# Gated cross-attention and expert feed-forward: attention by head pairs with scores laid out by keys

## What was changed

The hardware loops are gone; every engine's list is written out and sorted by planned times, with one head pair as the unit (32 pairs), and a feed-forward chunk as 0.224 units. In a pair, both heads stay where the projection put them, in the two 64-row halves of the partitions, and no copies to stacks are made. Each pair has a first pass of scores by queries, from the high parts alone, from which DVE takes the row maxima; the maxima are turned to a row (four small matmuls and a copy), and that row is the first term of a second pass of scores, by keys, whose exponential is already the transposed matrix that weighs the values. The keys are summed by POOL (two additions of 1024 columns) and a matmul with ones; the reciprocals are taken once for four pairs, spread to 64 rows each by DMA, and the output of a pair is multiplied by them on POOL. The 64-row matmuls stand in two stretches of each unit. The last two blocks' late work (output projection, second layernorm, routing) is placed among the feed-forward chunks. The loads are split by block, and their preparation is placed among the first pairs.

```diff
-SCHED = {
- "pe": {"Q": 0.042, "K": 0.141, "S0": 1.748, "S1": 2.107, "S2": 2.554, "S3": 2.721, "T0": 2.965, "T1": 3.345,
...
+PE_TURN = {"c": [(8, -4.14)], "w": [(8 * NBLK, -4.035), (8 * NBLK, -4.03)], "b": [(8 * NBLK, -2.02)], "x": [(8, -2.14)],
+           "Q": [(1, -1.28)], "K": [(1, -1.08)], "V": [(1, -1.34)],
+           "M": [(1, -0.82), (1, -0.65), (1, -0.54), (1, -0.52)], "N": [(1, -0.3)],
+           "S": [(1, 0.0), (1, 0.09), (1, 0.37)], "A": [(1, 1.2), (1, 1.52), (1, 1.6)],
+           "P": [(2, 2.29)], "O": [(4, 8.86)], "Z": [(8, 14.86)], "L": [(8, 17.86)], "G": [(8, 18.86)]}
...
+FPE_TURN = {"G": 0.0, "U": 0.3, "P": -0.8, "R": 3.9, "D": 3.6, "Z": 17.5}
...
-                    for part in range(2):
-                        ins = nc.tensor.matmul(bank[:, 0:T], q_st[:, h % SLOTS, c * P:(c + 1) * P],
-                                               k_st[:, h % SLOTS, part * KPART + at:part * KPART + at + T],
-                                               start=(part == 0), stop=(part == 1))
-                    ins.then_inc(att["scored"], 1)
...
-                    for t in range(TC):
-                        ins = nc.tensor.transpose(bank_t[n % NTB][:, t * P:(t + 1) * P],
-                                                  probs[:, n % PSLOT, t * P:(t + 1) * P], ident[:, :])
...
+                def scores(n):
...
+                    for hh in range(2):
+                        rows = slice(hh * DK, (hh + 1) * DK)
+                        ins = nc.tensor.matmul(bank[:, hh, 0:T], q_of(gp, 0)[rows, c * P:(c + 1) * P],
+                                               k_high(gp)[rows, at:at + T], start=True, stop=True)
...
+                def shifts(gp):
...
+                    for c in range(CH):
+                        ins = nc.tensor.matmul(bank[0:DK + 1, c * P:(c + 1) * P], nmax[:, gp % 2, c:c + DK + 1], ident_r[:, :],
+                                               start=True, stop=True)
...
+                def scores_t(n):
...
+                    for hh in range(2):
+                        nc.tensor.matmul(bank[:, hh, :], top_row[heads[hh], :], shift[heads[hh], gp % 2, :], start=True, stop=False)
+                    if j == 0:
+                        for k, (ks, qs) in enumerate(((0, 0), (0, 1), (1, 0))):
+                            for hh, rows in enumerate(heads):
+                                ins = nc.tensor.matmul(bank[:, hh, :], mem_k[rows, p, ks, :], q_of(gp, qs)[rows, :],
+                                                       start=False, stop=(k == 2))
...
+                                for hh, rows in enumerate(heads):
+                                    ins = nc.tensor.matmul(bank[:, hh, cols], keys[rows, :], q_of(gp, qs)[rows, cols],
+                                                           start=False, stop=(bb == BB - 1 and k == 2))
...
+                def sum_keys(dd):
...
+                        for i in range(4):
+                            ins = nc.tensor.matmul(bank_s[PART * i:PART * (i + 1), :], ones_half[:, dd % 2, :],
+                                                   part[:, i // 2, i % 2, :], start=(dd % 2 == 0),
+                                                   stop=(dd % 2 == 1 and k == len(keys) - 1))
...
+                    nc.scalar.activation(probs[:, gp % PSLOT, j, :, :], double_of("S", n)[:, :, :], ACT.Exp).then_inc(att["exped"], 1)
...
+                    nc.vector.tensor_reduce(nmax[:, gp % 2, c:c + DK + 1:DK], double_of("M", n)[:, :, 0:T], axis=AX.X, op=ALU.max,
+                                            negate=True).then_inc(att["maxed"], 1)
...
+                    nc.vector.reciprocal(recip[:, k * w:(k + 1) * w], bank_s[:, k * w:(k + 1) * w]).then_inc(att["recip_done"], 1)
...
-                        nc.gpsimd.tensor_tensor(probs[:, j, :], probs[:, j, :], rsum[:, j:j + 1].to_broadcast([P, T]),
-                                                ALU.mult).then_inc(att["normed"], 1)
...
+                        nc.gpsimd.tensor_tensor(total, at[:, 0], at[:, 1], ALU.add).then_inc(att["summed1"], 1)
...
+                        nc.gpsimd.tensor_tensor(total, total, at[:, 2], ALU.add).then_inc(att["summed"], 1)
...
+                    nc.gpsimd.tensor_tensor(o, o, r_bc[:, gp % RSLOT, :], ALU.mult).then_inc(att["normed"], 1)
...
+                    nc.gpsimd.tensor_tensor(oT[:, gp % GRP, 1, :], o_raw[:, gp % OSLOT, :], oT[:, gp % GRP, 0, :].bitcast(F32),
+                                            ALU.subtract).then_inc(att["o_lo"], 1)
```

More of the change, by code:

```diff
@@ L51 @@
 QSCALE = DK ** -0.5
-PSLOT = 8
-SLOTS = 4
+PART = 32
+SAME = PART // 2
 KW = S + MEM + S
[L55 to L59, removed]
-SCHED = {
[10 rows of a table removed]
[L86 to L131, removed]
@@ L140 @@
[L140 to L148, removed]
-    tasks = []
[L151 to L157, removed]
+PSLOT = 2
@@ new lines, with turns @@
+FIRST_ACT = {("u", 0): -4.9, ("u", 1): -4.85, ("b", 0): -4.8, ("c", 0): -4.5, ("x", 0): -4.4, ("w", 0): -4.3, ("w", 1): -4.2,
+             ("u", 2): -3.9, ("u", 3): -0.3, ("t", 0): 0.25}
+FIRST_DVE = {("s", 0): -4.9, ("u", 0): -4.8, ("n", 0): -4.7, ("c", 0): -4.5, ("x", 0): -4.4, ("w", 0): -4.3, ("w", 1): -4.2,
+             ("V", 0): -0.57}
+FIRST_POOL = {("r", 0): -4.8, ("u", 0): -4.7, ("u", 1): -1.4, ("u", 2): -0.4}
+def turns(table, ffn, first, late, own=(), last=()):
+    tasks = []
+    for kind, entries in table.items():
+        n = dict(own).get(kind, UNITS[kind])
+        for sub, (every, at) in enumerate(entries):
+            tasks += [(every * i + at, kind, i * len(entries) + sub) for i in range(n // len(entries))]
+    for kind, at in ffn.items():
+        for blk in range(NBLK):
+            early = NSH if blk == NBLK - 1 and kind in "RN" else 0
+            tasks += [(F0 + FT * (blk * NJ + u + at - early), "f" + kind, blk * FUNITS[kind] + u) for u in range(FUNITS[kind])]
+    tasks = [(F0 + FT * late[kind, n] if (kind, n) in late else first.get((kind, n), t), kind, n) for t, kind, n in tasks]
+    tasks += last
+    return [(kind, unit) for _, kind, unit in sorted(tasks)]
@@ L245, in flamingo_block @@
[L245 to L252, removed]
-            bank = banks[j % 7][:, :]
-            return d, bank.rearrange("p (h m) -> p h m", h=4) if NBLK <= j < NBLK + NMK else bank
@@ L457, in late_events @@
-        def late_events(name):
-            if name in ("route", "combined"):
-                return TURN[name]
-            return late(*MADE[name]) if name in MADE else 0
-        assert late(dve_turn, "H") == 4 and late(act_turn, "X") == 1
-        assert not any(late(t, "QKVB") for t in (pe_turn, act_turn, dve_turn))
-        def waiter(eng, blk):
-            def done(name, i, each=1):
-                eng.wait_ge(att[name], (blk + LEAD) * TURN[name] + (i + 1) * each)
-            return done
@@ new lines, in k_low, with block @@
+        def k_low(gp):
+            return qk[:, gp % 2, 2 * BLK + KW:]
+        def block(blk):
+            return slice(blk * BLK, (blk + 1) * BLK)
+        double = [es.enter_context(nc.psum_tensor(f"double{i}", [P, 2, BLK], F32)) for i in range(3)]
+        single = [double[2][:, i, :] for i in range(2)]
+        bank_o = es.enter_context(nc.psum_tensor("bank_o", [P, BLK], F32))
+        bank_s = es.enter_context(nc.psum_tensor("bank_s", [P, BLK], F32))
+        bank_g = [double[0][:, i, :] for i in range(2)]
@@ new lines, in flamingo_block @@
+        bank_u = [double[1][:, i, :] for i in range(2)]
+        bank_d, bank_c, bank_z = bank_o, single[0], single[1]
+        loads = sems("x_in0 x_in1 x_in2 x_in3 c_in0 c_in1 c_in2 c_in3 wq_in wk_in wv_in mk_in mv_in wo_in bias_in gate_in "
+                     "gain_in ident_in bv_in bo_in misc_in gu_in cleared tanh_done identr_done identb_done pad_done "
+                     "c_tr c_hi c_lo x_tr x_hi x_lo mk_tr mk_hi mk_lo small_tr small_copied w_hi wq_lo w_lo "
+                     "rows_set stat1 aggr1 var1 rstd1 ln1")
@@ new lines, in flamingo_block, with after @@
+        r_in = [att["r_in0"], att["r_in1"]]
+        def after(eng, sem, n, each=1):
+            if n >= 0:
+                eng.wait_ge(sem, (n + 1) * each)
+        pe_turn = turns(PE_TURN, FPE_TURN, FIRST_PE, LATE_PE)
+        S_DOUBLE, M_DOUBLE = (0, 1, 0), (2, 1, 2, 1)
+        SINGLE = {"c": 0, "x": 1, "V": 0, "Q": 1, "K": 0, "b": 1}
+        FIRST = {("c", 0), ("b", 0), ("x", 0)}
+        TAIL = {("O", NGRP - 2), ("O", NGRP - 1), ("Z", NBLK - 1), ("L", NBLK - 2), ("L", NBLK - 1),
+                ("G", NBLK - 2), ("G", NBLK - 1)}
@@ new lines, in last_on, with take_single, take_double @@
+        def last_on(bank, kind, n):
+            at = on_bank[bank].index((kind, n))
+            return on_bank[bank][at - 1:at]
+        def take_single(eng, kind, n):
+            for job in last_on(banks_of(kind, n)[0], kind, n):
+                left(eng, *job)
+            if (kind, n) == ("O", NGRP - 2):
+                after(eng, att["recip_done"], RECIPS * NGRP - 1)
+            return single_of(kind, n)
```

(160 more changed lines are left out.)

1415 lines of the change are left out of this document (711 added, 704 removed), and 13 rows, old and new, of tables (DVE_TURN, SCHED).

## The program it belongs to

```python
q = (layernorm(x) @ wq + bq)                      # heads of 64
k = concat(ctx @ wk + bk, mk);  v = concat(ctx @ wv + bv, mv)      # 384 keys
attn = softmax(q @ k.T / sqrt(64), axis=-1)
x = x + tanh(g_xattn) * ((attn @ v) @ wo + bo)
h = layernorm(x)
scores = softmax(h @ gate_w.T); top 2 of 8, renormalised, times 2.5 -> combine
y = einsum(combine, silu(h @ w_gate[e]) * (h @ w_up[e]) @ w_down[e])
x = x + tanh(g_ffn) * (y + silu(h @ sw_gate) * (h @ sw_up) @ sw_down)
```

## Baseline

| | value |
|---|---|
| time, median of 3 | 633.59 us (633.28 to 634.83) |
| profiled execution, its span | 632.1 us |
| PE busy | 564.5 us (89%), 3355 matmul records |
| DVE, ACT, POOL busy | 426.1, 410.7, 327.5 us |
| share of the 16 DMA engines, queue q1 | 46.7% (66.95 MB) |
| PE busy from 0 to 20 us | 0.30 us |
| PE busy from 100 to 400 us, three stretches of 100 | 95.68, 95.54, 95.30 us |
| PE busy from 450 to 480 us | 19.58 us |
| granted TensorE clock, mean of the span | 0.976 |

### Its profile

The page is one execution under the profiler, slowest core; times in us unless marked ns, Lnnn a source line. Parts: engine busy times, 40 slices in busy tenths (PEclk is TensorE's granted clock), DMA queues, the critical chain, the costliest instruction groups (busy, mean ns, idle before and its releaser), DMA issues.

```text
span 632.1 us, 13099 instructions
## 1 busy us (share of the span) xinstructions
PE 564.5 (89%) x3355; PEld 420.0 (66%) x3355; DVE 426.1 (67%) x1137; ACT 410.7 (65%) x1007; POOL 327.5 (52%) x356
## 2 busy tenths in 40 slices
PE   0489999999999999999999899999965999999996
PEld 0467777767776766777677577777743677777674
DVE  2756886657778675778766677867656655656473
ACT  0557777767777776677776787777753555565553
POOL 5635554644645455554554455545635554545464
PEclk9979999998999999999999999999986999999999
DMA  7846666755766576765676566666520000000000
GB/s 241 244 98 147 134 132 154 155 130 131 157 150 133 128 156 135 156 135 132 144 157 149 117 151 152 136 144 140 130 59 0 2 1 14 4 0 17 0 17 18
DMA packets 73690, 69.50 MB, mean 110 GB/s; under 512 B 7096, under 2 KB 63536, under 8 KB 73648
## 3 DMA queue, kind: packets, MB, share of 16 engines
q1 hardware_dynamic: 72448, 66.95, 46.7%
q10 hardware_dynamic: 1200, 2.12, 1.0%
HBM read 9.27 MB, written 1.05 MB: 16 GB/s over the span
## 4 chain that ended last, share of the span: by engine, by line
PE 43%; DMA 15%; SPq 14%; issue 8%; DVE 8%; ACT 8%; POOL 2%; ACTq 1%; DVEq 0%; POOLq 0%
DMA k_st<-qk_pair 13%; PE bank L766 10%; PE bank L672 7%; PE bank L687 6%; PE bank L706 5%; SPq L593 5%; PE bank L809 5%; SPq L596 4%; SPq L603 4%; ACT qk_pair L855 3%; DVE qk_pair L954 2%; PE bank L647 2%; DMA ffn_work<-in_ctx 2%; ACT probs L864 2%; PE bank L659 2%
## 5 line engine op out<-in xcount | busy, mean ns | idle before, releaser
L1195 POOL TENSOR_TENSOR probs<-probs,rsum 128x384 f32<-128x384 f32 x263 | 215.7, 834 | 201.9 <-DVE rsum L967 201.7
L864 ACT ACTIVATE probs<-bank,nmax 128x384 f32<-128x384 f32 x264 | 153.2, 584 | 54.9 <-DVE nmax L961 45.0
L672 PE MATMUL bank<-k_st,q_st 128*128 128x384 f32 x526 | 154.4, 375 | 13.8 <-DVE qk_pair L954 4.8
L961 DVE TENSOR_REDUCE nmax<-bank 128x1 f32<-128x384 f32 x264 | 140.0, 549 | 21.0 <-PE bank L672 18.0
L687 PE MATMUL bank<-ident,probs 128*128 128x128 f32 x801 | 135.7, 279 | 2.6 <-POOL probs L1195 1.6
L687 PEld LDWEIGHTS bank<-ident,probs 128*128 128x128 f32 x801 | 96.8, 141 | 39.5 <-issue 24.4
L1226 POOL TENSOR_TENSOR k_st<-ffn_work,k_st 128x512 fp32r<-128x512 f32 x60 | 77.5, 1293 | 69.5 <-ACT k_st L937 69.2
L872 ACT ACTIVATE pT<-bank 128x384 f32<-128x384 f32 x201 | 99.0, 494 | 20.4 <-PE bank L687 18.8
L672 PEld LDWEIGHTS bank<-k_st,q_st 128*128 128x128 f32 x526 | 83.5, 191 | 35.2 <-ACT probs L864 17.8
L706 PE MATMUL bank<-pT,v_sb 128*64 128x256 f32 x544 | 72.2, 386 | 0.7 <-ACT pT L872 0.7
L937 ACT ACTIVATE k_st<-ffn_work 128x512 fp32r<-128x512 f32 x58 | 36.6, 632 | 51.4 <-PE bank L809 45.2
(11 more groups left out here) (134 smaller groups left out, 755.5 us busy)
## 6 DMA issues: line engine op xcount, KB each, us to landing
k_st<-qk_pair SPq DMA_DIRECT2D x128, 256.0 KB, 3.8
q_st<-qk_pair SPq DMA_DIRECT2D x128, 128.0 KB, 2.3
k_st<-mem_k SPq DMA_DIRECT2D x128, 64.0 KB, 3.4
out<-ffn_work SPq DMA_DIRECT2D x4, 256.0 KB, 2.3
ffn_work<-in_L_ffn_w_gate SPq DMA_DIRECT2D x1, 704.0 KB, 4.6
ffn_work<-in_L_ffn_w_up SPq DMA_DIRECT2D x1, 704.0 KB, 6.2
qk_pair<-in_selector SPq DMA_DIRECT2D x1, 704.0 KB, 4.2
pT<-in_L_ffn_w_down SPq DMA_DIRECT2D x1, 704.0 KB, 4.8
```

What stands on the lines that cost most here:

```text
L672: ins = nc.tensor.matmul(bank[:, 0:T], q_st[:, h % SLOTS, c * P:(c + 1) * P], k_st[:, h % SLOTS, part * KPART + at:part * KPART + at + T], ...
L864: nc.scalar.activation(probs[:, j, :], bank_of("S", n)[:, 0:T], ACT.Exp, bias=nmax[:, j:j + 1], accum_out=psums[:, j:j + 1]).then_inc(att[ ...
L961: nc.vector.tensor_reduce(nmax[:, j:j + 1], bank_of("S", n)[:, 0:T], axis=AX.X, op=ALU.max, negate=True).then_inc(att["maxed"], 1)
L1195: nc.gpsimd.tensor_tensor(probs[:, j, :], probs[:, j, :], rsum[:, j:j + 1].to_broadcast([P, T]), ALU.mult).then_inc(att["normed"], 1)
```

## Timing with the edit

The edit saved 14.9% of the run time.

The changed kernel took 539.44 us (538.19 to 540.24, 4 runs) against 633.43 us before on the same chips: 0.8509 times the time, 95% interval 0.8492 to 0.8527, 94 us less. The forecast was 508 us with 485 to 540 as its range: the time is 31 us above the forecast and 0.6 us inside the upper end of the range.

What follows compares the result with a forecast made beforehand. The prediction took TensorE to bound the kernel, with POOL and DVE below it. Opening 22 us, 32 pairs 342, feed-forward 135 and about 9 for the late blocks and the end gave 508 us, range 485 to 540.

Steps and rivals of the forecast that it cites:

- POOL's share: POOL's work per head pair: two additions of 2.35 us and two operations of 1.29 us, 7.3 us, below TensorE's 10.7.
- The pair: TensorE's time per head pair after the change: 10.7 us, 342 us for 32 pairs.
- weighing: Weighing of the values in a head pair: stays as before, 2.9 us of TensorE's time.
- scores and shift together: Scores of a pair, maxima pass and by keys, halves side by side: 3.5 us; the prediction listed shift with the projections.
- q, k, v and output projections with the turned maxima: Projections, values, shift and output projection of a pair: 6656 columns, 3.0 us; turned maxima not named there.
- sums with ones: Matmuls with ones that sum the keys in a pair: add about 0.6 us.
- block work and waits: Work once a block and waits, per head pair on TensorE: about 0.7 us.
- 7680 columns, 3.5 us: 3072 maxima-score and 12288 by-keys columns on 64 rows, halves side by side, at 0.457 ns a column.
- What the change removes: Old work taken from each pair: 24 transposes, 4.1 us, and 6144 columns of stacked scores, 4.7 us.
- The opening: Start of the kernel: first full pair reached at about 22 us instead of 30.
- The feed-forward, the late blocks and the end: After the pairs: 135 us for four blocks of feed-forward, about 9 us for late blocks and end.
- The rival for a slower kernel: Row halves run one after the other, 3.5 us more a pair, plus 0.7 us waits: 642 us; slower given 0.04.

## Afterwards

### Why the time fell by 94 us, and where the forecast missed

**The main cause.** Of the 95.6 us by which the profiled span fell, 65 came from the head pairs, 17 from the opening and 14 from what follows the pairs. TensorE's time per head pair went from 13.0 to 11.2 us, and that rests on the two heads' 64-row matmuls running at the same time in the two row halves of the array. With each of these matmuls widened to all 128 rows, number, order and columns unchanged, the kernel took 629.1 us instead of 539.4, almost the 633.4 us of before. The new form of the attention issues far more columns for its scores (15360 a pair with the shift, after 6144 columns and 24 transposes before). Run one after the other they cost more than what they replace (7.3 us a pair against 6.4; 457 us for all pairs against 433), and run side by side they cost less (4.3 us a pair; 368). Everything else that the change brought, such as the 50 MB less of DMA traffic and the transposes that are gone, was in the 629.1 us kernel too, so none of it wins the pairs' time without the overlap.

**What bounds the kernel.** The forecast said that TensorE did, before and after, and that POOL and DVE would stay below. That held: TensorE was busy 99.8 of the 100 us from 100 to 200 us, 97.6 and 93.8 in the next two hundreds, and in the first of them POOL 76.1, DVE 65.8, ACT 57.9. POOL's share is 8.5 us a pair, where 7.3 were forecast. With each reduction of DVE cut from 768 columns to 64 the time fell by 5.6 us only. The page "TensorEngine Tiling (Array Packing)" of the Trainium skill, in "PSUM Bottleneck", warns that after a fourfold speedup of TensorE the copies out of PSUM may become the limit; here, with two halves side by side, DVE's late reading of the banks cost those 5.6 us and was not the limit.

**The pair.** The forecast summed 10.7 us; 11.2 were measured (26.9 to 385.0 us for 32), 16 us in all. Its terms: weighing 2.9 forecast, 2.9 measured; scores and shift together 3.5 forecast, 4.3 measured; q, k, v and output projections with the turned maxima 3.0 forecast, 3.3 measured; sums with ones 0.6 and 0.5; block work and waits 0.7 and 0.2. The term that was too small is "7680 columns, 3.5 us": it took every side-by-side column at 0.457 ns, the rate of the full-array matmuls of the feed-forward, and no more. The scores by keys inside a stretch did run at that rate (0.71 us for 12 matmuls, where 0.70 were due), but the first pass took 1.34 us where 0.70 were due. With DVE's reductions cut from 768 columns to 64, the four matmuls that stand together took 0.44 us instead of 0.64, so at least 0.2 us of it is a wait for DVE.

The rest sits mostly at the borders, where the shape of the array changes. The first two shift matmuls behind the projections take 0.33 us, the same two inside a stretch 0.23, and when they use all 128 rows, so that no shape changes, 0.46 to 0.48 us in either place. The single tiles of the first pass, which stand beside the weighing, take 0.28 us for 384 side-by-side columns, where 0.18 were due. This second surplus is no matter of the row halves: with all rows in use the same tiles take 0.45 to 0.46 us where 0.35 were due; what still changes there is the columns, from 128 to the 64 of the weighing. In the same way the six value projections of 256 columns took 0.71 us before the change behind other full-array work, and take 0.81 behind the weighing now. A change of shape thus costs 0.10 us, and the two stretches of a pair have four of them, 0.4 us a pair, 13 us in the kernel; three of the four stay when the scores use all rows. The same page of the Trainium skill, in "Key Properties", says that switching the tiling mode drains TensorE; the 0.10 us at each border is in line with that, though no run shows that it is a drain.

**What the change removes.** The forecast gave the transposes 4.1 us a pair and the stacked scores 4.7, from busy times of records that overlap. From start to start they took 2.7 and 3.75 us. These figures were not in its sum, which was built up from the new work, so the total did not suffer; a forecast by subtraction would have promised 2.4 us a pair too much.

**The opening.** The forecast had the first full pair at 22 us instead of 30. In the trace of before, the first projection starts only at 34.2 us, so the old opening was longer than it said. In the changed kernel the first projection starts at 17.2 and the first scores by keys at 26.9, 5 us later than forecast. The chain is loads, layernorm, transposes and weights, and the first pair of maxima, shift and scores has little beside it to fill TensorE. With the later blocks' preparation placed ahead of the first pair instead of among the pairs, the first projection started at 43.1 us and the kernel took 562.8 us, 23.4 more.

**The feed-forward, the late blocks and the end.** The forecast had 135 us for the chunks and 9 for the late blocks and the end, 144 in all. Measured were 148.4 us to TensorE's last work (385.0 to 533.4), of which 2.5 us are one wait in routing, and 3.1 us from there to the end of the span. The measured time is 2.9 us above the span of the profiled execution, and the sum had no term for that. That the late work should be hidden was right: planned ahead of the chunks instead of among them it cost 23.6 us (563.1 us), as the old passage of 27 us with its clock of 0.62 suggested.

**The sum.** Opening 5, pairs 16, feed-forward 4, end and measurement 6: these are the 31 us between 508 and 539. All four are on the slow side, and nothing made up for them; that the time still lies in the range is a matter of 0.6 us.

**The rival for a slower kernel.** The forecast named the halves running one after the other, with 642 us. The condition did not hold, and when it was made to hold the kernel took 629 us. The mechanism was the right one to fear: the overlap is worth 2.8 us a pair, where 3.5 were forecast. The 0.7 us of waits a pair that the forecast added did not come, as TensorE was busy 199.7 of 200 us there.

### What to carry to other kernels

Here two matmuls of 64 rows on different halves of the array, adjacent in the order, cost as much as one of 128 rows. A reformulation that more than doubles the score columns but pairs the heads can be faster, and it lives or dies by this. Price each change of the array's shape, of rows or of columns (0.10 us here), so gather work of one shape in few stretches. Build a forecast of a full engine from start-to-start times, not from busy times, and add the pipeline's fill, the late blocks and the tail as terms of their own; late chains belong among independent chunks (23.6 us here).

### What the runs showed of the hardware

- With the matmuls of one head issued ahead of the other's, and each head on its own half of the array's rows, matmuls of the second half started before earlier issued ones of the first: both 512-column shift matmuls began 13 ns apart though three others stood between them. Which half a record belongs to is not in the trace; it follows from the order issued. The kernel lost 24.5 us by this order, not the 89.6 us that it lost with no overlap. How far ahead a half may run was not measured; three matmuls were seen.
- Adjacent matmuls on the two halves started 0 to 20 ns apart (4 in the median, 100 to 300 us), and each half went through 256 columns in 0.118 us (12 matmuls in 0.71 us), as the whole array did with 128 rows (12 in 1.43 us).
- A change of the part of the array in use cost 0.10 us: between 128*128 and 64*128 (0.33 against 0.23 us for two shift matmuls), between 64*128 and 128*64 (0.28 us for a tile of 384 side-by-side columns that 0.18 would pay), and also between 128*128 and 128*64, with no change of rows (0.45 us for a tile of 768 columns that 0.35 would pay; 0.81 against 0.71 us for six matmuls of 256 columns).
